# Rounding and norms moved from VectorE to ScalarE, a bias matmul folded away, and a rebuilt prologue in a four-stage graph network

## The edit

ScalarE instead of VectorE now rounds the gelu outputs (gh) and applies the norm ahead of the feed-forward and the three norms of the tails, as x times rstd plus a column (-mean times rstd) that VectorE works out with one small instruction (`nmr_columns`). The bias b2 is added to beta1, so that it comes in with the residual, and its effect on the first product is taken off b1 by a small product at the start; the matmul of ones with b2 is gone, and the residual matmuls follow the first W2 products. In the prologue the column vectors are loaded as rows and transposed, SyncE's queue issues the tables and small tensors that ScalarE's had issued, and the weight pieces and folds come in another order. All step constants of the slots are new. The diff, cut to its core:

```diff
-FF1_AT = (11, 92, 132, 292)
-GELU_AT = (11, 128, 272, 337)
-GH_AT = (61, 201, 306, 361)
-GL_AT = (57, 153, 242, 396)
-FF2_AT = (239, 294, 437, 439)
-FF2_LOW_AT = (338, 346, 478, 484)
+FF1_AT = (10, 28, 205, 224)
+GELU_AT = (98, 118, 334, 376)
+GH_AT = (184, 247, 435, 491)
+GL_AT = (293, 341, 380, 465)
+FF2_AT = (343, 354, 499, 544)
+FF2_LOW_AT = (391, 449, 531, 557)
...
-PIECES_AT = (60, 260)
+PIECES_AT = ((-3, 60), (-3, 270), (-1, 330), (0, 40), (0, 260), (1, 60), (1, 260), (2, 60), (3, 60), (4, 60), (5, 60), (6, 60))
...
             load_x(0, 0, 0)
             load_adjM(0, 0, 0)
-            for k in range(2):
-                load_x(0, 0, 1 + k)
-                load_piece(k)
+            load_piece(0)
+            load_piece(1)
+            load_x(0, 0, 1)
+            load_tables()
+            load_x(0, 0, 2)
             load_x(0, 0, 3)
...
-            act.wait_ge(*i_b2z(0, 1))
-            for k in range(3):
-                rows = b2x[32 * k:32 * k + 1, :].rearrange("a (l d) -> a l d", l=L)
-                for c in range(KC):
-                    act.dma_start(rows[:, :, c * (P + 2):c * (P + 2) + P],
-                                  b2.rearrange("(a l) d -> a l d", a=1)[:, :, c * P:(c + 1) * P]).then_inc(i_b2x.sem, 16)
+            at = 0
+            for src, n in ((b1, NB1), (g1, NG1), (beta1, NG1), (g2, NG1), (b2, NG1), (attn_w[1:L, :], NAW)):
+                act.dma_start(rows[at:at + n, :], src.rearrange("l (c p) -> (l c) p", p=P)).then_inc(i_colrows.sem, 16)
+                at += n
+            act.wait_ge(*i_colsT(0, 1))
+            act.activation(cols[:, :], ps[:, TB, 0:NCOL], ACT.Copy).then_inc(i_colsready.sem, 1)
...
+                if h == M_HN:
+                    act.wait_ge(*n1_nmr(c.n, 1))
+                    for g in range(GM):
+                        i = act.activation(wh[:, g, :], wh[:, g, :], ACT.Identity, scale=rstd[N1][:, g:g + 1],
+                                           bias=nmr[N1][:, g:g + 1])
+                    i.then_inc(hn_ready.sem, 1)
...
+                    if h == N_Z[stage_no - 1]:
+                        act.wait_ge(*w.q_nmr(q, stage_no))
+                        for g in range(G):
+                            i = act.activation(w.zN[:, g, :], xt[s][:, g, :], ACT.Identity, scale=rstd[w.stat][:, g:g + 1],
+                                               bias=nmr[w.stat][:, g:g + 1])
+                        i.then_inc(w.q_z.sem, 1)
...
+                if h in GH_AT:
+
+                    p = GH_AT.index(h)
+                    act.wait_ge(*gf_ready(n, p + 1))
+                    if p >= NS:
+                        act.wait_ge(*g_used(n, p + 1 - NS))
+                    elif exists(it, o - 1):
+                        act.wait_ge(*g_used(before, FP + p + 1 - NS))
+                    act.activation(gh[:, (FP * o + p) % NS, :], gf[:, (FP * o + p) % NG, :],
+                                   ACT.Copy).then_inc(gh_ready.sem, 1)
...
+            def nmr_columns(i, rstd_ready, done, seg, k=1):
+
+                dve.wait_ge(*rstd_ready(seg, k))
+                dve.scalar_tensor_tensor(nmr[i][:, :], mv[i][:, :, 0], -1.0, rstd[i][:, :], ALU.mult,
+                                         ALU.mult).then_inc(done.sem, 1)
...
-                if h == M_HN:
-                    normalise(N1, lambda g: wh[:, g, :], lambda g: wh[:, g, :], n1_rstd, hn_ready, c.n)
+                if h == M_NMR:
+                    nmr_columns(N1, n1_rstd, n1_nmr, c.n)
...
-                    if h == N_Z[stage_no - 1]:
-                        normalise(w.stat, lambda g: w.zN[:, g, :], lambda g: xt[s][:, g, :], w.q_rstd, w.q_z, q, stage_no)
+                    if h == N_NMR[stage_no - 1]:
+                        nmr_columns(w.stat, w.q_rstd, w.q_nmr, q, stage_no)
...
-                if (o, h) == (-LEAD, 270):
+                if (o, h) == (-LEAD, 300):
+                    dve.wait_ge(*i_colsready(0, 1))
+                    dve.tensor_copy(b2hl[:, :, :, 0], b2T[:, :, :]).then_inc(i_b2.sem, 1)
+                    dve.wait_ge(*i_b2(0, 1))
+                    dve.tensor_tensor(b2hl[:, :, :, 1], b2T[:, :, :], b2hl[:, :, :, 0].bitcast(F32), ALU.subtract)
+                    dve.tensor_tensor(beta1T[:, :, :], beta1T[:, :, :], b2T[:, :, :], ALU.add).then_inc(i_b2.sem, 1)
+                if (o, h) == (-1, 312):
...
+                if h == 1 and o in range(0, SL, NSTR):
+                    l = o // NSTR
+                    dve.wait_ge(*i_fold_b(0, l + 1))
+                    for t in range(2):
+                        i = dve.tensor_tensor(b1T[:, l, :], b1T[:, l, :], ps[:, TB, 0:2 * FC].rearrange(
+                            "p (c t) -> p c t", t=2)[:, :, t], ALU.subtract)
...
-                    dve.tensor_copy(gh[:, (FP * o + p) % NS, :], gf[:, (FP * o + p) % NG, :]).then_inc(gh_ready.sem, 1)
...
-                    for g in range(GM):
-
-                        pe.matmul(y[g], onesb[:, :], b2s[:, l * DX:(l + 1) * DX], start=True, stop=False,
-                                  skip_group_check=True)
-
-                        for k in range(KC):
-                            pe.matmul(y[g][:, k * P:k * P + P + 2], hT[s][:, k, g * P:(g + 1) * P],
-                                      resI[:, min(l, LX - 1), (2 - 2 * k):(2 - 2 * k) + P + 2], start=False, stop=False,
-                                      skip_group_check=True)
...
-                            pe.matmul(y[g], gh[:, r, m:m + P], w[:, l, c, :], start=False, stop=False,
+                            pe.matmul(y[g], gh[:, r, m:m + P], w[:, l, c, :], start=(w is W2h and c == 0), stop=False,
+                                      skip_group_check=True)
+                if p == 0:
+                    for g in range(GM):
+                        for k in range(KC):
+                            pe.matmul(y[g][:, k * P:k * P + P + 2], hT[s][:, k, g * P:(g + 1) * P],
+                                      resI[:, min(l, LX - 1), (2 - 2 * k):(2 - 2 * k) + P + 2], start=False, stop=False,
                                       skip_group_check=True)
...
             pe.wait_ge(*i_ident(0, 2 + LX))
+            pe.wait_ge(*i_colrows(0, i_colrows.per))
+            pe.transpose(ps[:, TB, 0:NCOL], rows, identf[0:NCOL, 0:NCOL]).then_inc(i_colsT.sem, 1)
             schedule(pe, init, ff, main, tail)
```

More of the change, by code:

```diff
@@ new lines @@
+GL_AT = (293, 341, 380, 465)
+FF2_AT = (343, 354, 499, 544)
+FF2_LOW_AT = (391, 449, 531, 557)
+M_N2, M_N2_RS, M_XN, M_XB, M_X1 = 147, 253, 211, 273, 262
+M_LN0, M_LN0_RS, M_Z0, M_MASK = 0, 195, 223, 207
+M_SCORES, M_T, M_MAX, M_EXP = 397, 470, 419, 525
+M_ET, M_ET_COPY, M_RECIP = 618, 583, 572
+M_AGG, M_HP, M_N1_RS, M_NMR, M_HN = 675, 698, 796, 846, 930
+M_HT, M_HT_COPY, M_HTH, M_HTL = 1049, 1056, 1090, 1112
+COUNT_AT = (14, 136, 431, 433)
+TREE_AT = (373, 478)
+N_AT = (297, 803, 2135)
+N_RS = (361, 874, 2209)
@@ new lines @@
+N_Z = (411, 971, 2215)
+N_NMR = (368, 881, 2192)
+N_ZT = (445, 1040, 2352)
+N_ZT_COPY = (480, 1014, 2261)
+G1_V = (450, 454, 467, 497)
+G1_V_COPY = (484, 488, 490, 493)
+G1_SCORES, G1_T, G1_MAX, G1_EXP = 542, 529, 552, 549
+G1_ET, G1_ET_COPY, G1_RECIP, G1_AGG, G1_ELU_EXP, G1_ELU = 674, 612, 650, 728, 711, 771
+G2_V = (1092, 1116, 1121, 1133)
+G2_V_COPY = (1072, 1082, 1146, 1158)
+G2_BT, G2_BT_COPY = 1151, 1170
+G2_SUM = (1302, 1510, 1745, 1932)
+G2_LEAKY = (1361, 1517, 1770, 1992)
+G2_MAX = (1408, 1529, 1810, 1998)
@@ L88 @@
+G2_EXP = (1515, 1720, 1885, 2002)
+G2_ET = (1572, 1806, 1999, 2059)
+G2_ET_COPY = (1696, 1794, 1988, 2058)
+G2_AGG = (1721, 1859, 2018, 2101)
+G2_AGG_COPY = (1724, 1881, 2012, 2094)
+G2_BACK, G2_X3 = 2127, 2132
+G3_CNT, G3_CNT_COPY, G3_RES = 2204, 2213, 2342
+G3_OUT = (2360, 2365, 2379, 2389)
+G3_SUM = (2367, 2387)
+PIECES_AT = ((-3, 60), (-3, 270), (-1, 330), (0, 40), (0, 260), (1, 60), (1, 260), (2, 60), (3, 60), (4, 60), (5, 60), (6, 60))
 class Seg:
@@ L158, in build, with columns @@
         table = sb("table", [NLAB, D])
[L159 to L163, removed]
+        NB1, NG1, NAW = L * FC, L * KC, LX * 2 * KC
+        NCOL = NB1 + 4 * NG1 + NAW
+        cols = sb("cols", [P, NCOL])
+        def columns(at, n, c):
+            return cols[:, at:at + n].rearrange("p (l c) -> p l c", c=c)
+        b1T = columns(0, NB1, FC)
+        g1T, beta1T, g2T, b2T = [columns(NB1 + k * NG1, NG1, KC) for k in range(4)]
+        awT = cols[:, NB1 + 4 * NG1:NCOL].rearrange("p (l t c) -> p l t c", l=LX, t=2)
+        b2hl = sb("b2hl", [P, L, KC, 2], F32R)
         batt = sb("batt", [P, H])
@@ L208, in build @@
         rstd = [sb(f"rstd{i}", [P, ng[i]])[:, :] for i in range(4)]
+        nmr = [sb(f"nmr{i}", [P, ng[i]])[:, :] for i in range(4)]
         nmx = sb("nmx", [P, GM])
@@ L257, in build @@
             t.append(in_main("", [P, G, w]))
-        for t in (ve, rstd):
+        for t in (ve, rstd, nmr):
             t.append(in_main("", [P, G]))
@@ L285, in build @@
         i_zero = signal("i_zero")
-        i_small = signal("i_small", 8, 16)
-        i_awT = signal("i_awT", 4, 16)
```

(112 more changed lines are left out.)

83 lines of the change are left out of this document (9 added, 74 removed).

## The computation

```python
h = relu(layernorm(x));  x = x + L0_gnn(h, adj, ...)     # three transformer-like layers
h = relu(layernorm(x));  x = x + L1_gnn(h, adj, W, a)    # one-head graph attention, elu
h = relu(layernorm(x));  x = x + L2_gnn(h, adj, ...)     # eight-head graph attention, relu
h = relu(layernorm(x));  x = x + L3_gnn(h, adj, ...)     # h + two linear maps + sum of bias[adj]
# x: 64 graphs x 128 nodes x 256 features, float32; adj: 64 x 128 x 128

def L0_gnn(x, adj, attn_w, attn_b, W1, b1, W2, b2, g1, beta1, g2, beta2):
    mask = adj + eye > 0
    for l in range(3):
        scores = leaky_relu(x @ attn_w[l, :256] [:, None] + x @ attn_w[l, 256:] [None, :] + attn_b[l], 0.2)
        attn = softmax(where(mask, scores, -inf))
        h = layernorm(x + attn @ x) * g1[l] + beta1[l]
        ff = gelu(h @ W1[l] + b1[l]) @ W2[l] + b2[l]     # W1: 256 x 1024, W2: 1024 x 256
        x = layernorm(h + ff) * g2[l] + beta2[l]
    return x
```

## Baseline

| | before |
|---|---|
| median of 3 runs | 2249.09 us (2243.29 to 2250.89) |
| the profiled execution | 2247.68 us, span 2246.0 us |
| TensorE matmul (PE) busy | 1967.0 us, 88% |
| VectorE (DVE) busy | 1766.2 us, 79% |
| ScalarE (ACT) busy | 1423.5 us, 63% |
| GpSimd (POOL) busy | 1143.1 us, 51% |
| chain that ended last | PE 40%, DVE 22%, ACT 18%, issue 9%, POOL 8%, DMA 2% |

### Profiler output for the unedited kernel

How to read it: one execution, slowest core, us unless ns; L and a number is a source line. 1 busy time by engine, 2 the same in 40 slices (tenths; PEclk the granted TensorE clock), 3 DMA queues, 4 the chain that set the end, 5 groups by cost and what they waited for, 6 DMA issues and landing times.

```text
span 2246.0 us, 45316 instructions
## 1 busy us (share of the span) xinstructions
PE 1967.0 (88%) x14980; PEld 1805.9 (80%) x14980; DVE 1766.2 (79%) x5746; ACT 1423.5 (63%) x3691; POOL 1143.1 (51%) x1229
## 2 busy tenths in 40 slices
PE   1899899988999889998999889998899989999746
PEld 1799788978889788987888779897888888888633
DVE  6877977878778787878878788887878888777663
ACT  1555585746868466765757558684676757575353
POOL 2456655456545564556545565555655555555300
PEclk9899999999999999999999999999999999999865
DMA  4201010110001110111101100011110101010010
GB/s 123 72 14 39 6 44 20 51 39 23 25 20 55 34 43 24 34 30 30 44 20 50 37 23 28 20 56 34 33 34 25 39 29 44 20 44 25 20 48 29
DMA packets 75902, 79.99 MB, mean 36 GB/s; under 512 B 10850, under 2 KB 66180, under 8 KB 75652
## 3 DMA queue, kind: packets, MB, share of 16 engines
q1 hardware_dynamic: 65472, 73.68, 10.3%
q10 hardware_dynamic: 10180, 3.20, 0.6%
HBM read 68.21 MB, written 8.65 MB: 34 GB/s over the span
## 4 chain that ended last, share of the span: by engine, by line
PE 40%; DVE 22%; ACT 18%; issue 9%; POOL 8%; DMA 2%; ACTq 1%; DVEq 0%; POOLq 0%; SPq 0%
PE ps L1450 9%; ACT u L899 6%; PE ps L1303 5%; PE ps L1475 4%; PE ps L1484 4%; PE ps L1431 3%; DVE st L948 3%; PE ps L1369 3%; PE ps L1318 3%; ACT gf L927 3%; PE ps L1390 2%; POOL gl L739 2%; POOL rstd L692 2%; DVE z L960 2%; PE ps L1432 2%
## 5 line engine op out<-in xcount | busy, mean ns | idle before, releaser
L739 POOL TENSOR_TENSOR gl<-gf,gh 128x512 fp32r<-128x512 f32 x384 | 555.3, 1446 | 759.9 <-DVE gh L1293 759.9
L927 ACT ACTIVATE gf<-ps,b1T 128x256 f32<-128x256 f32 x768 | 322.3, 474 | 139.3 <-PE ps L1450 125.0
L1450 PE MATMUL ps<-hTh,W1h 128*128 128x256 f32 x1536 | 341.8, 304 | 0.0
L1450 PE MATMUL ps<-hTl,W1h 128*128 128x256 f32 x1536 | 311.4, 284 | 5.7 <-POOL hTl L716 5.7
L1450 PE MATMUL ps<-hTh,W1l 128*128 128x256 f32 x1536 | 312.1, 285 | 0.0
L1475 PE MATMUL ps<-W2h,gh 128*128 128x258 f32 x1536 | 261.0, 292 | 6.5 <-DVE gh L1293 6.2
L1293 DVE CAST gh<-gf 128x512 fp32r<-128x512 f32 x384 | 182.0, 476 | 92.3 <-ACT gf L927 92.1
L1450 PEld LDWEIGHTS ps<-hTh,W1h 128*128 128x128 f32 x1536 | 245.6, 191 | 8.3 <-issue 3.1
L1475 PE MATMUL ps<-W2l,gh 128*128 128x258 f32 x1536 | 248.5, 284 | 0.0
L1450 PEld LDWEIGHTS ps<-hTl,W1h 128*128 128x128 f32 x1536 | 240.3, 191 | 6.8 <-POOL hTl L716 6.8
L1450 PEld LDWEIGHTS ps<-hTh,W1l 128*128 128x128 f32 x1536 | 239.7, 191 | 0.0
(11 more groups left out here) (229 smaller groups left out, 4494.4 us busy)
## 6 DMA issues: line engine op xcount, KB each, us to landing
u<-target_rows SPq DMA_DIRECT2D x60, 512.0 KB, 3.9
xc<-in_x_dram SPq DMA_DIRECT2D x64, 128.0 KB, 2.6
xt<-in_x_dram SPq DMA_DIRECT2D x16, 512.0 KB, 4.6
out_dram<-V SPq DMA_DIRECT2D x15, 512.0 KB, 3.3
u<-in_L_gnn_W_dram SPq DMA_DIRECT2D x12, 512.0 KB, 3.7
adjM<-in_adj_dram SPq DMA_DIRECT2D x32, 128.0 KB, 2.1
adjT<-in_adj_dram SPq DMA_DIRECT2D x15, 256.0 KB, 3.9
xc<-target_rows SPq DMA_DIRECT2D x4, 512.0 KB, 4.3
```

The lines of the kernel that those rows point to most:

```text
L739: pool.tensor_tensor(gl[:, (FP * o + p) % NS, :], gf[:, (FP * o + p) % NG, :], gh[:, (FP * o + p) % NS, :].bitcast(F32), ALU.subtract).the ...
L927: i = act.activation(gf[:, (FP * o + p) % NG, c * CM:(c + 1) * CM], ps[:, FF1 + p % 2, c * CM:(c + 1) * CM], ACT.Gelu, bias=b1T[:, l, 2 * ...
L1450: ins = pe.matmul(ps[:, FF1 + p % 2, c % 2 * CM:(c % 2 + 1) * CM], w[:, l, k, c * P:(c + 1) * P], v[s % 2][:, k, :], start=(i == 0 and k = ...
```

## Forecast, written ahead of the run

The prediction took TensorE to bound the long middle and summed 2249 - 42 (bias matmuls) - 22 (earlier head) + 10 (queueing on ScalarE) = 2195 us, with a range from 2140 to 2245 us.

## Timing with the edit

Change in run time: -2.6%.

| | before | after |
|---|---|---|
| median | 2247.85 us (4 runs) | 2187.35 us (2184.98 to 2188.75, 4 runs) |
| ratio of the times | 1 | 0.9744, 95% interval 0.9729 to 0.9758 |
| span of the profiled execution | 2246.0 us | 2183.3 us |
| ScalarE's table loads, from the groups | 279 | 221 |

What follows compares the result with a forecast made beforehand.

Steps and rivals of the forecast that it cites:

- TensorE is the bound, so 42 of the bias matmuls' 53 us are won: Long middle: TensorE limits it, so removing 192 bias matmuls, 53.0 us of busy time, wins 42 us.
- What moves between VectorE and ScalarE does so only through waits, and costs 10 us: Long middle: moved work matters only through waits; gelu, rounding, exponentials and copies queueing on ScalarE add 10 us.
- 25 us sooner, counted as 22, in the head: Prologue: first W1 products start some 25 us earlier; folding delays the first W2 products, so 22 us are counted.
- The load of ScalarE was forecast as 219 us in 260: Long middle: 384 roundings (229 us) and 372 norm tiles (149 us) raise ScalarE to about 219 us in 260, 84%.
- VectorE was forecast at 174 us in 260: Long middle: VectorE loses rounding and two sets of norms, 318 us in all, and falls to about 174 in 260.
- The last tail stays as it is: End of the kernel: the last tail was expected to stay unchanged, with no term in the sum.
- The rival, ScalarE holding up gelu or rounding in its queue (2281 us): 96 segments: ScalarE's new order delays gelu or rounding 1 us more in each, costing 96 us; chance of slower 0.14.

## Looking back

### Why the time was right and its main step wrong

The forecast was 2195 us and the time 2187, but the sum came out by luck: its terms do not hold one by one. **The main cause of the gain is the move of roundings and norms to ScalarE together with the order that was made for it, about 55 of the 60 us when it is added last:** a kernel with the new prologue and without the bias matmuls, but with the old engines and the old order, takes 2241.86 us, 0.9993 of the kernel before, and the changed kernel differs from it in nothing but engines and order. Neither half works alone: the work on ScalarE in the old order takes 2622.6 us, the new order with the work on VectorE 2432.1 us. The parts do not add up, so the 60 us can be divided in other ways: taken out last, the bias matmuls are worth 23 us and not 0. The move and the order with the old prologue were not run, so how much of the 55 us needs the earlier start is open.

- **"TensorE is the bound, so 42 of the bias matmuls' 53 us are won": wrong, the step that failed.** Taken out of the kernel before, they change nothing (ratio 0.9998, 0.9985 to 1.0011); a somewhat lower granted clock (0.949 against 0.955 over the profiled execution) does not hide the forecast gain, since ten of the loop's twelve segments kept their length within 0.5 us. The 92% that TensorE was busy there was no proof of a bound, and the 53 us were no measure of the matmuls: a matmul's record overlaps the next one's. From the start of a bias matmul to that of the next product the trace of before has 0.11 us, 22 us for all 192, and without them the busy time went from 1967 to 1960 us only. So even on a TensorE without a free moment they were worth some 22 us and not 42. The wait of 20 us ahead of the bias matmuls passed to the next product, as the prediction had it, and the one for the rounded activations grew from 6.2 to 9.8 us. Put back into the changed kernel they cost 23 us, of which about 17 lie where the loop branches back, in a second pause and a lower clock, not in the matmuls' own time. The 0.11 us, in two lines of TensorE's timeline of before (start us, us, operation):

```profile
846.86 0.28 PE L1463 MATMUL ps<-b2s,onesb 65*128 65x258 bf16 x1
846.98 0.61 PE L1467 MATMUL ps<-resI,hT 128*128 128x130 f32 x4
```

- **"What moves between VectorE and ScalarE does so only through waits, and costs 10 us": the waits were the gain.** TensorE stood idle for 100.4 us ahead of the transposes of the tails' normed input and stands for 14.3 us now, while a wait for another product of ScalarE grew from 8.8 to 55.1 us; its idle time in all fell by 61 us, 29 of them in the head and 30 in the middle. With the tails' norms alone put back on VectorE in the changed kernel the wait is 46.4 us and the time 2227.7 us, 40 us more. In the old order on ScalarE it is 94.6 us: the engine alone does not end it. So the order took about half of this wait and, in that order, the engine most of the rest.
- **Which engine held the middle before? Both, by load or by delay, which were not told apart.** With the roundings a quarter as wide on VectorE the kernel before took 2222.9 us, without any table load on ScalarE 2212.7 us. Each relief alone gave 21 to 31 us. Segment by segment ScalarE went from 99% busy to 41% within one iteration while VectorE had up to 94%; averages of 67 and 81% showed neither.
- **"25 us sooner, counted as 22, in the head": the size was right, but it is no term of a sum by itself.** The first W1 product came 21.6 us earlier. With the old engines and order the lead shrank to 7 us by the twelfth segment and to 1.6 us by the last, and the time was the same. In the changed kernel 18.4 us of it are left at the twelfth segment. Why the old order loses it was not taken apart further. What shows is that in the first twelve segments TensorE was idle for 22.2 instead of 16.4 us, at a granted clock of 0.93 instead of 0.97, and over 1560 us of the middle the clock was 0.96 against 0.98; whether the clock is cause or effect is open.
- **The load of ScalarE was forecast as 219 us in 260, and 220 were measured, by errors that cancel.** A norm tile took 0.59 us, not the 0.4 estimated, and 58 table loads of 1.28 us went away with the new order, which the forecast did not count; 260 us of the faster kernel also hold about 3% more of the work.
- **VectorE was forecast at 174 us in 260 and took 198.** The small instruction for the column (-mean times rstd) took up to 1252 ns and 72 us in all, and the apply of another norm was stretched as well (the last section).
- **"The last tail stays as it is": right,** 143.1 and 143.5 us.
- **The rival, ScalarE holding up gelu or rounding in its queue (2281 us), did not come in the new order.** In the old order ScalarE does hold TensorE up, at a far larger cost than priced, but mostly with other work: TensorE waits 102.4 us for a copy ahead of the aggregation, 94.6 us for the tails' normed input and 19.1 us for rounded activations.

What also stays open: which of the new steps carry the order's part. No single step was changed alone.

### What to carry to other kernels

A high busy share of an engine whose instructions overlap is no proof that it is the bound, and a group's busy time is no price: take the instructions that you mean to remove out of the kernel first, and see whether the time moves. In a pipeline with fixed program order on each engine, look at busy shares segment by segment, since 99 and 41% average to a harmless number, and look for the one wait of the limiting engine that is longest. A move of work from one engine to another and the order of both engines are one change: either alone can cost more than both bring.

### What the runs showed of the hardware

**VectorE waits for GpSimd inside its instructions.** The column instruction, 128x2 or 128x4 elements, took 148 ns at least, 164 in the median and 1252 at most. Two answers of the timeline of after, VectorE's and GpSimd's, for one such case:

```profile
908.54 1.24 DVE L994 SCALAR_TENSOR_TENSOR nmr<-mv,rstd 128x2 f32<-128x2 f32 x1 [0.59 <-POOL rstd L732]
```

```profile
908.47 1.29 POOL L779 TENSOR_TENSOR gl<-gf,gh 128x512 fp32r<-128x512 f32 x1
```

It started 0.07 us behind a subtraction of GpSimd and ended with it. All 57 column instructions that began while such a subtraction (gl) ran ended 14 to 22 ns behind it, 51 of them after over 700 ns; the other 84 took 197 ns at most. The same lengthened the 128x258 apply of the norms where it reads SBUF alone (xc): its mean went from 482 to 677 ns, and all 29 of over 700 ns ended 282 to 289 ns behind such a subtraction. The apply of the same size that reads PSUM (wx) stayed at 478 ns (482 before). The Trainium skill, page "SBUF — State Buffer", section "SBUF: two separate sides", says that VectorE with two inputs in SBUF and GpSimd take a shared pair of ports for a whole instruction, and the loser blocks; the trace agrees, with 1240 ns for what takes 164. The lesson for a price: a tiny VectorE instruction with two operands in SBUF cost the rest of the GpSimd subtraction beside it.

**A loop's branch costs TensorE a pause, and not the same in each kernel.** All five times that the loop branches back TensorE idled with no releaser, for 2.75 to 3.37 us in the changed kernel and 1.55 to 1.92 in the one before; behind the last pass, where it does not branch, there is no such pause. With 24 more matmuls in the iteration of the changed kernel it idled for 2.62 to 3.16 us and then again for 1.96 to 2.25. The Trainium skill, page "Runtime: NRT & Kernel Launch", section "Instruction fetch mechanics", says that a taken branch out of the loaded pages stalls until the target's page has been fetched; the pauses fit that, but no run here shows a fetch as their cause.
